# Fewer early attention scores ahead of the first feed-forward turn of a fused transformer layer

### What is the reference?

```python
h = concat([tok(images, W_lin, b_lin, cls_token), txt], axis=1)   # 325 tokens x 192
h = h + attn(layernorm(h))     # 12 heads of 16, rms-normed and rotated q and k, causal softmax, projection
h = h + ffn(layernorm(h))      # silu(x @ gate) * (x @ up) @ down: shared, plus routed by the top 2 of 3

# in attn
scores = einsum('bthd,bshd->bhts', q, k) * 0.12
probs = softmax(where(causal, scores, min))
y = einsum('bhts,bshd->bthd', probs, v)
return y @ c_proj_w.T
```

### Which lines change?

Two scores of the second image are issued ahead of the first turn, not four; the other ten come within it. ACT does the second norm directly behind the second exp, and keeps the last q group behind it. The value of the first four heads moves from ahead of the turn into it, behind unit 11 with the other two groups. The warming steps are set anew: one more while loading, two for six ahead of the first image's scores, none for four ahead of the projection, and six and then four around the turning of the second norm, for two times four between the early scores.

```diff
@@ -92,11 +92,11 @@
 VALUE_BANK = [2, 3, 0]
 LONE_ROUTER_UNIT = 2
 WARM_BANK, WARM_COLS = (7, 2, 4), [512, 256]
-LOAD_STEPS, WARM_STEPS = 3, [8, 6, 4, 4]
+LOAD_STEPS, WARM_STEPS = 4, [8, 2, 6, 4]
 HIDE = -2.0 ** 17
 SPLIT_BEHIND = {2: 2, 4: 3}
 FIRST_SCORE_UNIT = 3
-EARLY_SCORES, EARLY_BANK, EARLY_VALUE_BANK = 4, [0, 6], 4
+EARLY_SCORES, EARLY_BANK = 2, [0, 6]
 EARLY_PAIRS = EARLY_SCORES // 2
 KEEP_BANK = [0, 1, 6, 7, 0, 1]
 TURNS_AT = [(0, 1), (2,), ()]
@@ -565,7 +565,8 @@
                     if later(b):
                         pe.wait_ge(summed.sem, summed.at(b - 1, SUMS))
                     else:
-                        pe.wait_ge(y_kept.sem, y_kept.at(1, 1))
+                        pe.wait_ge(qt_kept.sem, qt_kept.at(1, GROUPS))
+                        pe.wait_ge(kt_kept.sem, kt_kept.at(1, GROUPS))
                 elif k == 2:
                     if A:
                         pe.wait_ge(qt_kept.sem, qt_kept.at(b + 1, 2))
@@ -648,13 +649,13 @@
 
             def value(g, b, F, bank=None):
 
-                if g == 0 or b == 1 and g == 1:
+                if g == 0:
                     pe.wait_ge(v_kept.sem, v_kept.at(b, TILES))
                     if F:
                         pe.wait_ge(h_ready.sem, h_ready.at(b - 1, UNITS - 2))
                 elif g == 2:
                     pe.wait_ge(exp_done.sem, exp_done.at(b, 2 * PAIRS))
-                if b == 0 or b == 1 and 4 * g + 4 <= EARLY_SCORES:
+                if b == 0:
                     pe.wait_ge(exp_done.sem, exp_done.at(b, 4 * g + 4))
                 else:
                     pe.wait_ge(masked.sem, masked_at(b, 4 * g + 4))
@@ -802,7 +803,7 @@
                     if not A and k == LONE_ROUTER_UNIT:
                         router(b3)
                 if A:
-                    for g in range(1 if i == 1 else 0, GROUPS):
+                    for g in range(GROUPS):
                         if g == 2:
                             pe.wait_ge(exp_done.sem, exp_done.at(b2, 2 * PAIRS))
                             router(b3)
@@ -938,7 +939,6 @@
             for n in range(2, 4):
                 start_qk_turn(n, 1)
             embed_last(1)
-            keep_warm(2, WARM_BANK[1])
             project_y(0, False)
             early_score(0)
             embed_last(2)
@@ -946,15 +946,10 @@
             for n in range(4, 2 * GROUPS):
                 start_qk_turn(n, 1)
             embed_last(3)
-            early_score(2)
-            keep_warm(3, WARM_BANK[1])
-            early_score(3)
-            keep_warm(3, WARM_BANK[1])
+            keep_warm(2, WARM_BANK[1])
             pe.wait_ge(exp_done.sem, exp_done.at(1, EARLY_SCORES - 1))
             norm2_turn(0)
-            pe.wait_ge(qt_kept.sem, qt_kept.at(1, GROUPS))
-            pe.wait_ge(kt_kept.sem, kt_kept.at(1, GROUPS))
-            value(0, 1, False, EARLY_VALUE_BANK)
+            keep_warm(3, WARM_BANK[1])
             turns(turn)
 
         @block.scalar
@@ -1187,15 +1182,12 @@
             for h in range(2):
                 keep_high(h, yt[:, 2 * h, :], START_YT_BANK + h, yt_turned, 0, yt_hi)
             start_keep_q(1, 1)
-            for n in range(2):
-                exp(n, 1, EARLY_BANK[n % 2])
-            start_keep_q(2, 1)
-            for n in range(2, EARLY_SCORES):
+            for n in range(EARLY_SCORES):
                 exp(n, 1, EARLY_BANK[n % 2])
             act.wait_ge(n2_ready.sem, n2_ready.at(0, 1))
             norm2(0)
             keep_n2_high(0)
-            keep_y(0, 1, EARLY_VALUE_BANK)
+            start_keep_q(2, 1)
             turns(turn)
 
         @block.gpsimd
```

### What did one profiled run look like?

The page is one execution under the profiler, slowest core; times in us unless marked ns, Lnnn a source line. Parts: engine busy times, 40 slices in busy tenths (PEclk is TensorE's granted clock), DMA queues, the critical chain, the costliest instruction groups (busy, mean ns, idle before and its releaser), DMA issues.

```text
span 251.1 us, 4658 instructions; the slowest of 8 cores (246.0 to 251.1 us)
## 1 busy us (share of the span) xinstructions
PE 234.9 (94%) x1788; PEld 215.4 (86%) x1788; DVE 163.4 (65%) x448; ACT 123.1 (49%) x252; POOL 61.1 (24%) x102
## 2 busy tenths in 40 slices
PE   4898989989979999999999999999999999999994
PEld 1767979969959898998999979989999788999994
DVE  6047998936818875789874457798544566466752
ACT  2034866885556864455667853555666412123200
POOL 7020215003503750060045520610255202000000
PEclk9999998999999999999999999999999999999999
DMA  6999405001170000000122000001220000100001
GB/s 135 301 311 325 158 8 148 9 3 53 34 261 3 0 3 1 3 0 0 55 87 59 4 0 4 0 3 47 78 79 0 3 0 0 44 0 0 3 0 40
DMA packets 7542, 14.19 MB, mean 57 GB/s; under 512 B 1484, under 2 KB 5600, under 8 KB 7392
## 3 DMA queue, kind: packets, MB, share of 16 engines
q1 hardware_dynamic: 7008, 12.89, 16.5%
q0 software_dynamic: 512, 1.00, 1.7%
HBM read 8.89 MB, written 1.00 MB: 39 GB/s over the span
## 4 chain that ended last, share of the span: by engine, by line
PE 76%; DVE 9%; ACT 7%; issue 3%; DMA 3%; POOL 1%; POOLq 0%; DVEq 0%; ACTq 0%
PE ps L502 71%; PE ps L506 4%; DMA once<-in_first 3%; ACT wide L973 2%; PE ps L743 1%; ACT qt_up L964 1%; ACT qt L964 1%; DVE o L1324 1%; DVE rms L1396 1%; DVE rms L1376 1%; DVE stats L1341 1%; POOL rstd L1223 1%; DVE rms L1394 1%; ACT probs L993 1%; ACT rotated L964 1%
## 5 line engine op out<-in xcount | busy, mean ns | idle before, releaser
L502 PE MATMUL ps<-xt,wf 128*128 128x326 f32 x480 | 80.9, 318 | 1.0 <-ACT qt_up L964 0.7
L502 PEld LDWEIGHTS ps<-xt,wf 128*128 128x128 f32 x480 | 72.2, 189 | 1.7 <-ACT qt_up L964 0.9
L502 PE MATMUL ps<-w_down_s,ht 128*128 128x192 f32 (+1 forms) x288 | 50.1, 328 | 1.2 <-DVE o L1324 1.2
L502 PEld LDWEIGHTS ps<-w_down_s,ht 128*128 128x128 f32 (+1 forms) x288 | 44.2, 174 | 4.0 <-DVE o L1324 1.9
L1298 DVE SCALAR_TENSOR_TENSOR once<-once,ps 128x326 f32<-128x326 f32 x48 | 23.6, 493 | 33.0 <-ACT once L981 32.8
L993 ACT ACTIVATE probs<-ps 128x792 f32<-128x792 f32 (+1 forms) x48 | 31.5, 668 | 21.3 <-PE ps L502 21.0
L981 ACT ACTIVATE once<-ps 128x326 f32<-128x326 f32 x48 | 21.3, 443 | 26.2 <-PE ps L502 26.0
L1305 DVE TENSOR_TENSOR ht<-once,ps 128x326 f32<-128x326 f32 x48 | 23.8, 495 | 1.6
L1215 POOL TENSOR_TENSOR probs<-probs,const 128x512 f32<-128x512 f32 x16 | 19.4, 1215 | 13.6 <-ACT probs L993 13.6
L502 PE MATMUL ps<-qt,kt 128*128 128x326 f32 (+2 forms) x72 | 20.7, 290 | 0.5 <-ACT probs L993 0.5
L973 ACT ACTIVATE wide<-h,rstd 128x192 f32<-128x192 f32 (+1 forms) x30 | 14.5, 522 | 11.2 <-POOL rstd L1227 11.2
(11 more groups left out here) (129 smaller groups left out, 370.0 us busy)
## 6 DMA issues: line engine op xcount, KB each, us to landing
ht<-in_w_ffn SPq DMA_DIRECT2D x2, 768.0 KB, 10.0
raw_apart<-in_w_ffn SPq DMA_DIRECT2D x2, 768.0 KB, 13.8
kt<-kt SPq DMA_DIRECT2D x16, 81.5 KB, 2.0
probs<-in_x_cols SPq DMA_DIRECT2D x2, 591.0 KB, 9.3
once<-in_first SPq DMA_DIRECT2D x2, 583.5 KB, 7.5
w_down_s<-in_w_down SPq DMA_DIRECT2D x1, 1152.0 KB, 7.2
probs<-in_w_rows SPq DMA_DIRECT2D x1, 772.0 KB, 8.2
out<-o SPq DMA_DIRECT2D x4, 192.0 KB
```

What stands on the lines that cost most here:

```text
L502: return nc.tensor.matmul(dst, lhs, rhs, start=first, stop=last)
```

### What were the times without the change?

| | |
|---|---|
| median of 3 runs | 251.04 us (250.92 to 251.62) |
| the profiled execution's own time | 252.86 us |
| its span, slowest core (core 3) | 251.1 us |
| spans of all cores | 246.0 to 251.1 us |
| mean granted clock of core 3 | 0.993 |
| TensorE (PE) busy | 234.9 us, 94% |
| DVE busy | 163.4 us, 65% |
| ACT busy | 123.1 us, 49% |
| POOL busy | 61.1 us, 24% |

### What happened to the run time?

Run time went down by 0.66%.

The changed kernel took 250.28 us (median of 20 runs, 249.22 to 251.53), the kernel before in runs beside it 251.84 us (20 runs). The ratio is 0.9934 with a 95% interval of 0.9916 to 0.9952: by the ratio 1.66 us faster, between 1.2 and 2.1 us. The profiled execution took 250.9 us, its slowest core (core 7) 249.1 us.

The account below looks back on a forecast made before the run. TensorE, 94% busy, was taken to bound nearly all of the span. Unit 0 starting 4.4 us earlier, less 2.1 given back in the turn, makes 2.3; less 0.2 for slack between engines, 248.9 us, range 247.5 to 250.3.

Parts of the forecast that it names:

- The norm, 2.6 us: Before the first turn: ACT starts image 1's second norm once POOL's scale is ready, not behind keeping q and two exps; 2.6 us gained.
- The four warming matmuls ahead of the projection, 1.0 us: On the way into the first turn: without them the projection starts once its operands are finished, 1.0 us earlier.
- The first warming step, two matmuls for six ahead of the first image's scores, 0.8 us: Ahead of image 1's first score: fewer warming matmuls let ACT's chain of exps start about 0.8 us earlier.
- The work moved into the turn, 2.1 us: In the first turn, TensorE-limited: value of the first heads costs 1.2 us, two more scores about 0.7, exps and masking 0.2.
- The 0.2 us set aside for two more exps on ACT and a masking on POOL: In the first turn: two more exps on ACT and one more masking on POOL may cost 0.2 us.
- Nothing further down: Behind the first turn: the forecast's sum lists no gain or loss there.
- The way to slower, the clock, 252.0 us: With ten fewer warming matmuls, a second, longer stretch at half clock would end at about 252.0 us; slower given 0.06.

### Why was the prediction near, and which terms were off?

The forecast was 248.9 us, 2.1 us under the kernel before, with a range of 247.5 to 250.3; measured were 250.28 us, and a gain of 1.66 us (1.2 to 2.1). The time lies at the very edge of the range. Of the 1.4 us between them 0.8 is the starting point: the forecast counted from 251.04 us, the median of 3 runs of the kernel before, which took 251.84 in 20. The rest is in the terms. Two carried the gain and were right; one gain was taken too large and one cost a little too large, and a loss that the sum didn't have came on top. That the gain came out as near as it did is in part these errors offsetting each other.

The main cause of the gain is that ACT, the engine that does the norms, no longer puts other work ahead of the first image's second norm, whose result opens the first feed-forward turn: 2.6 us less of waiting on every core, of which 1.8 us are given back by work moved into that turn.

- **The norm, 2.6 us: right, and the main cause of the gain.** The step said that ACT would do the first image's second norm as soon as POOL's scale was there. The wait went from 2.65 to 0.04 us on every core. With the new order alone, the warming matmuls ahead of it as before, it was 0.04 us too, and from the second image's first projection matmul to the end that kernel took 0.8 us less than the one before at full clock. Its whole time, 251.13 us at a ratio of 0.9991 (0.9966 to 1.0015), doesn't show a gain by itself.
- **The four warming matmuls ahead of the projection, 1.0 us: right.** They stood ahead of attention's output projection of the first image. From the transposes of y to that projection it took 4.8 instead of 5.85 us, in every kernel without them; 0.1 us came back up to the scale.
- **The first warming step, two matmuls for six ahead of the first image's scores, 0.8 us: mis-sized.** The step took most of ACT's idle 0.96 us ahead of its first exp for a gain. The first exp did come 0.9 us earlier, but the fifth score needs the doubling of q (a DMA that copies q's rows within the core's memory), which doesn't depend on the warming: TensorE halted 0.3 to 0.6 us at it on seven of eight cores, and 0.5 to 0.8 of the 0.9 us went. Full-clock cores kept 0.1 to 0.4 us. Of the two cores whose clock fell between 30 and 40 us one kept 0.9 us and the other 0.4. On four cores the profile lays this wait at the exps' door and on three it names the copy; on all seven the score starts 0.13 to 0.14 us behind the copy's landing.
- **The work moved into the turn, 2.1 us: 1.8 us.** Two scores and value's first heads lengthened the first turn from 26.65 to 28.45 us. The 0.2 us set aside for two more exps on ACT and a masking on POOL weren't needed.
- **Nothing further down: wrong, 0.6 to 1.1 us.** The sum has no term behind the first turn, and so took all that lies there to be shifted as a whole. But ten matmuls fewer moved the place where TensorE's next 16 KB of instructions are fetched, from about 1.6 us to between 4.8 and 5.9 us behind the first unit of the second turn. There it falls on the doubling of k (again a DMA that copies rows): on the slowest core one issue took 1.68 instead of 0.58 us and a landing 2.9 instead of 1.8 us, and the turn's first score waited 0.6 to 1.1 us on seven of eight cores. On the eighth the block came at 3.4 us, and nothing waited. With the six warming matmuls ahead of the norm's transposes cut into sixteen narrower ones, so that the count was that of before, the wait was gone on all eight cores and the kernel took 249.19 us, 0.9907 of before (0.9875 to 0.9939, which overlaps with the changed kernel's interval: the wait is settled, its share in the whole time is likely).
- **The way to slower, the clock, 252.0 us: not in the changed kernel, but near.** The forecast spoke of ten fewer warming matmuls; it is six fewer and one more while loading (the page counts ten matmuls fewer in all, with the mask matmuls of two scores and the loading step counted twice), and the low stretch that it priced at 1.7 us costs 1.5. No core of the changed kernel was low between 40 us and its last few microseconds in the profile. With ten tiny matmuls at the very front an earlier block of instructions fell on the doubling of q, TensorE waited 1.4 to 1.8 us there on seven of eight cores, their clock fell to half, and that execution took 256.34 us; another of the same kernel, with no such fall in its mean clocks, took 252.69. With six warming matmuls ahead of the first scores, and tiny ones at the front as well, no core was low there, and it took 250.60 us. So the four warming matmuls that went may be the margin against such a wait; that isn't shown, as the two kernels differ in the place of the blocks as well.

Added up at full clock: -0.2 - 1.0 + 0.1 - 2.6 + 1.8 + 0.9 is -1.0 us, and the cores' own time from the second image's first projection matmul went from 213.8 to 212.7 us (medians), 1.1 less. Over the timed runs cores with a mean clock under 0.998, mostly by the low stretch at 30 to 40 us, had spans of 247.6 us after in the median, for 248.8 in the runs of the kernel before beside the experiments; the others had 245.5 and 246.6. So the cores gained 1.1 to 1.2 us each; the gain of 1.66 us in the whole time has no stage for its last half microsecond, and its interval begins at 1.2.

### What carries over to other kernels?

An engine that finds its input ready and is busy with something less urgent is the best place to look: the distance from the ready time to the start (2.65 us here) is what leaves the path, almost to the hundredth, and what the moved work costs where it lands (1.8 us here) comes off it. A head start, though, is worth only what the next wait leaves of it, so each early operation's other inputs, doublings by DMA among them, have to be looked up before it is counted. And when a distant, untouched part of a long program gets slower, see where its instruction blocks are fetched: a few instructions more or fewer, in a place that has slack, move them. They move every later block too, so filler at the very front can spoil an earlier stretch, as it did here, and the filler's own count is to be read from the trace: each of the tiny matmuls stood there twice.

### What did the runs show of the hardware?

- A single 16 KB block of instructions, fetched while a row-doubling DMA was being issued and landing, lengthened one issue on SyncE to between 1.21 and 1.71 us on six cores, instead of 0.58 (on core 0 to 0.93), and the landing of a 40.8 KB copy from 1.8 to 2.9 us on core 7. 3.4 us behind the turn's start and earlier the block cost nothing there, on 57 cores of eight kernels; 4.8 us behind it and later it did, on 7.
- The same holds for another copy: the doubling of q that the fifth score needs landed 2.6 to 3.0 us behind its issue in the changed kernel, and 3.2 to 4.9 us with ten tiny matmuls at the front, where a block came 0.2 to 2.1 us behind the first score.
- Each of the 16-column matmuls that read the tile of ones stands twice in the trace, with two weight loads: ten more of them made 1,798 of 1,778.
- The blocks' place follows TensorE's instruction count: SyncE's program was the same in all kernels. That the blocks are TensorE's is inferred from this and from their number; the trace doesn't name their engine.
- Which step of the DMA's way is held up by such a fetch, the issue's own descriptors or the shared engines, is open.
- In the profiled executions, a wait of 1.4 to 1.8 us within the first image's scores was followed by a clock at or near half for 5 to 10 us on all seven cores that had it, one of 1.0 to 1.3 us (the kernel before with other counts of warming matmuls and seven tiny ones) on two of eight, there for up to 15 us, and one of 0.3 to 0.7 us on none. The low stretch at 30 to 40 us, in all kernels on some cores and not on others, costs 1.5 us (19.85 against 18.4 us for the same work).
